# One program for both attention passes: features and finishes moved beside the matmuls, second pass by column halves

## The chip, the cores and the metric

The kernel runs on one core of one Trainium2 chip. The metric is the device time of one execution in microseconds. Every time below is from one profiled execution or from the timed runs of the kernel before.

## What is computed

Four blocks with residuals work on x (4096 tokens x 128 features) and a dense 4096 x 4096 adjacency matrix. The change touches the last two, cut here to what matters:

```python
x = x + gcn(layernorm(x), adj, W)
x = x + sliced_state_space_mixer(layernorm(x), ...)

def graph_attention(x, h0, a, temp, adj):
    e = leaky_relu(x @ a[:F] + (x @ a[F:]).T, 0.2)
    U = softmax(where(adj > 0, e, -9e15), axis=1)
    prop_u, rowsum = 0.5 * U @ x, sum(0.5 * U * U, axis=1)
    feat = prop_u - x * rowsum[:, None] + (1 - sigmoid(temp)[2]) * x
    feat = where(abs(feat) > 1e-6, abs(feat) - 1e-6, 0) * sign(feat)
    pu = U @ feat
    odd = feat - c3 * pu
    even = pu + odd * rowsum[:, None]
    return c1 * even + (1 - c1) * (c0 * odd + (1 - c0) * h0)
x = x + graph_attention(layernorm(x), h0, a, temp, adj)

def routed_mlp(x):      # every 64 tokens have one of 16 experts
    h = relu(x @ Wi.T + bi)
    for l in range(2):
        h = relu(h @ Ws[l].T + bs[l] + h @ Wr[l, e].T + br[l, e] + h)
    return h @ Wo.T + bo
x = x + routed_mlp(layernorm(x))
```

## The kernel before, in words

x lies in SBUF as 32 tiles of 128 tokens (`core.x`), and the mask of the adjacency matrix as 32 tiles of 128 x 4096 bytes (`core.mask`; the matrix is transposed, so a tile holds 128 source tokens and all 4096 targets). Each stage is one block in which TensorE, VectorE, ScalarE, GpSimd and SyncE (SP, which issues the loads) run their own hand-written program. They meet by semaphores. The order of instructions on each engine is the order of the code, and between two blocks all engines meet.

**First pass** (`propagate_first`, L1353). A unit is one tile of source tokens times one half of the targets, 64 units, half by half. ScalarE makes the raw weights from the row factors (L1394, `z`, a ring of 3 buffers of 2048 columns). VectorE adds and masks them (L1406, `scalar_tensor_tensor` of z with the mask, here called the product), then compares them (L1412, `lower`, bytes for the sums of squares). TensorE multiplies by x in f32, four matmuls of 512 columns each in two records, 8 records a unit (L1441), and after each pair of units adds the sums with 16 small fp8 matmuls (L1431). Half-way VectorE copies the sums (L1416), TensorE turns them, VectorE adds them up (L1350, L1351), and ScalarE copies the accumulators of half 0 (L1389).

**Features** (`features`, L1464), a block of its own: the second half's copies (L1502, L1515), then four groups of 8 tiles. For each TensorE turns the result (L1484), VectorE makes the reciprocals and row sums (L1526 to L1530), ScalarE scales x (L1507), VectorE subtracts, adds and thresholds (L1536 to L1545).

**Second pass** (`propagate_second`, L1549). A unit here is one source tile times 1024 targets, 128 units, tile by tile, so all eight banks of PSUM accumulate to the end. ScalarE makes `above` (L1604), VectorE the product (L1622), TensorE multiplies by the features (L1644). Beside this VectorE builds `rest` from x as it was, from h0 and from the features (L1629, L1634): SP loads all of the old x first (L1573, 2 MB) and h0 tile by tile (L1577). As tiles of the mask are used up, SP loads the experts' weights over them (L1764, 4 MB for each of two layers, and nine small loads, L1785). GpSimd adds the identity to the shared expert's weights (L1591) and adds these to all 16 routed experts with two accumulating DMAs (L1595).

**End of the attention** (`attention_finish`, L1652): for each of 8 banks ScalarE copies (L1667), TensorE turns (L1676), and VectorE combines with `rest` (L1689) and takes the statistics of the tokens (L1694).

**Experts** (`routed_mlp`, L1788): statistics of all tokens (L146 to L153), root, reciprocal, while GpSimd adds the output bias to x (L1842) and TensorE runs 12 warming matmuls (L2000). Then 32 steps, one for each tile t: SP picks the weights of two experts for each tile (L1859, ring of 4), TensorE runs layer 0, VectorE copies the rows (L1915), TensorE turns them back (L1986), ScalarE adds the bias (L1879), and the same for layer 1 a step later. Every fourth step VectorE normalises four tiles (L1907), and it finishes four with the residual (L1922), which GpSimd stores (L1846).

## Time and profile before

| What | us |
|---|---|
| Median of 3 timed runs (lowest, highest) | 1217.59 (1216.89, 1219.92) |
| The profiled execution, its own time | 1220.35 |
| Its span in the trace | 1218.6 |
| TensorE busy, share of the span | 1021.4, 84% |
| VectorE busy | 786.1, 65% |
| ScalarE busy | 596.0, 49% |
| Start of TensorE's first attention matmul | 519.6 |
| Start of the stage between the passes, by its window | 784.6 |
| Start of the second pass on TensorE | 823.0 |
| Start of the experts' first matmul | 1091.6 |

Times in the rows below count from the start of the span. A window row gives, for a stretch, the busy time and number of instructions of TensorE, of its weight loads, of VectorE, ScalarE and GpSimd, then the mean granted clock of TensorE (1.00 is 2.4 GHz, 0.50 is 1.2 GHz), the share of DMA time and GB/s. A timeline row has start, duration, engine, line, instruction, output and inputs; in square brackets stands how long the engine had been idle before it, and what ended that. Rows of several equal instructions are merged, with their count.

### The profile page before, as it was taken

To read this page: it belongs to the slowest core of one execution; us is meant where nothing else is said; L and a number is where in the kernel's file an instruction comes from. 1 tells how busy PE (TensorE), PEld (TensorE's weight loads), DVE (VectorE), ACT (ScalarE), POOL (GpSimd) and SP (SyncE) were. 2 spreads that over 40 slices of the span, in tenths; PEclk is the share of its full clock that TensorE was granted. 3 is DMA by queue.
4 is the path that set the end of the run, shared out by engine and by line. 5 is a ranking of instruction groups with operands and counts; after the bars stand their busy time and mean duration, and the time that the engine had idled before them with its cause. 6 is when DMAs were issued, how large, how long until landed. Compare 5 with 4: busy or idle time off the path is not lost. (4 is left out here: it accounts for less than half of the span.)

```text
span 1218.6 us, 12542 instructions
## 1 busy us (share of the span) xinstructions
PE 1021.4 (84%) x3992; PEld 503.1 (41%) x3992; DVE 786.1 (65%) x1221; ACT 596.0 (49%) x1080; POOL 40.8 (3%) x56
## 2 busy tenths in 40 slices
PE   1878889996798857399999999808999999759997
PEld 1333334443466646234443444403333333325654
DVE  4333444455797618898897988685888888763332
ACT  3434332214697312455555555334777777415654
POOL 0000000000000111000000000000000200020000
PEclk9999999999899879789999999957999999959999
DMA  8999999990723666000000000002031495036885
GB/s 292 419 420 420 420 417 421 414 348 18 221 104 129 243 212 228 31 1 1 1 1 1 1 1 1 0 5 75 9 149 42 148 189 104 1 138 235 308 298 196
DMA packets 73200, 202.86 MB, mean 166 GB/s; under 512 B 7030, under 2 KB 21270, under 8 KB 64695
## 3 DMA queue, kind: packets, MB, share of 16 engines
q1 hardware_dynamic: 66806, 186.28, 40.4%
q0 software_dynamic: 6336, 15.86, 6.0%
q8 instruction: 30, 0.49, 0.2%
q14 instruction: 28, 0.22, 0.1%
HBM read 141.30 MB, written 18.87 MB: 131 GB/s over the span
## 5 line engine op out<-in xcount | busy, mean ns | idle before, releaser
L426 PE MATMUL gcn_acc<-gcnp_cols,gcnp_y 128*128 128x512 f32 x512 | 230.2, 607 | 43.1 <-DMA gcnp_cols<-in_adjT 24.3
L1644 PE MATMUL att_acc<-att2p_z,keep_x 128*128 128x512 f32 x512 | 226.8, 606 | 30.2 <-DVE att2p_z L1622 30.1
L1441 PE MATMUL att_psum<-att1p_z,keep_x 128*128 128x512 f32 x512 | 231.3, 604 | 13.8 <-DVE att1p_z L1406 13.8
L1604 ACT ACTIVATE att2p_above<-attn_r_rows,attn_token 128x1024 f32<-128x1024 f32 x128 | 158.7, 1241 | 75.0 <-DVE att2p_z L1622 69.9
L1394 ACT ACTIVATE att1p_z<-attn_r_rows,attn_token 128x2048 f32<-128x2048 f32 x64 | 133.9, 2095 | 122.0 <-PE att_psum L1441 119.7
L1622 DVE SCALAR_TENSOR_TENSOR att2p_z<-att2p_above,attn_token,masked_mask 128x1024 f32<-128x1024 f32 x128 | 164.6, 1287 | 41.5 <-PE att_acc L1644 41.3
L426 PEld LDWEIGHTS gcn_acc<-gcnp_cols,gcnp_y 128*128 128x128 f32 x512 | 97.4, 194 | 175.2 <-issue 170.4
L1406 DVE SCALAR_TENSOR_TENSOR att1p_z<-att1p_z,attn_token,masked_mask 128x2048 f32<-128x2048 f32 x64 | 150.3, 2348 | 16.7 <-ACT att1p_z L1394 16.5
L1644 PEld LDWEIGHTS att_acc<-att2p_z,keep_x 128*128 128x128 f32 x512 | 89.8, 193 | 166.9 <-DVE att2p_z L1622 100.2
L1441 PEld LDWEIGHTS att_psum<-att1p_z,keep_x 128*128 128x128 f32 x512 | 95.5, 192 | 137.4 <-issue 120.6
L344 ACT ACTIVATE gcnp_rows<-gcnp_rows 128x1344 f32<-128x1344 f32 (+7 forms) x56 | 75.8, 1353 | 147.0 <-DMA gcnp_rows<-in_adj 146.7
L388 DVE TENSOR_SCALAR masked_mask<-gcnp_cols 128x2048 uint8<-128x2048 f32 x64 | 77.1, 1222 | 19.7 <-DMA gcnp_cols<-in_adjT 19.6
L1412 DVE TENSOR_SCALAR att1p_lower<-att1p_z,attn_token 128x2048 uint8<-128x2048 f32 x64 | 82.3, 1286 | 6.7
L1915 DVE COPY mlp_rows<-mlp_layer_ps 128x256 f32<-128x256 f32 x64 | 27.2, 425 | 87.8 <-PE mlp_layer_ps L1977 87.8
L1879 ACT ACTIVATE mlp_hT<-mlp_back_ps,mlp_bias 128x64 f32<-128x64 f32 x256 | 56.2, 329 | 40.0 <-PE mlp_back_ps L1986 39.3
L609 ACT ACTIVATE slig_e<-slig_logits,slig_neg_top 128x64 f32<-128x64 f32 x256 | 54.4, 372 | 6.8 <-DVE slig_neg_top L647 6.8
L1306 PE MATMUL scat_out_ps<-keep_wc,scat_swT 128*128 128x128 f32 x256 | 34.0, 298 | 16.5 <-DMA scat_swT<-swT_scratch 16.5
L1306 PEld LDWEIGHTS scat_out_ps<-keep_wc,scat_swT 128*128 128x128 f32 x256 | 33.6, 214 | 19.3 <-issue 17.5
L1977 PE MATMUL mlp_layer_ps<-mlp_picked,mlp_h0T 128*64 128x256 f32 x256 | 36.1, 405 | 3.6 <-DMA mlp_picked<-masked_mask 2.1
L692 PE MATMUL slig_logits<-keep_wc,slig_xnT 128*128 128x512 f32 x64 | 33.0, 640 | 3.7 <-ACT slig_xnT L602 3.7
L1977 PE MATMUL mlp_layer_ps<-mlp_picked,mlp_hT 128*64 128x256 f32 x256 | 35.6, 400 | 0.0
L700 PE MATMUL slig_gath<-slig_xn,slice_sw 128*128 128x128 f32 x256 | 33.0, 285 | 2.0 <-DVE slice_sw L656 2.0
(303 smaller groups left out, 910.7 us busy)
## 6 DMA issues: line engine op xcount, KB each, us to landing
gcnp_cols<-in_adjT SPq DMA_DIRECT2D x64, 1024.0 KB, 10.5
mlp_picked<-masked_mask SPq DMA_DIRECT2D x64, 512.0 KB, 3.5
scat_swT<-swT_scratch SPq DMA_DIRECT2D x16, 512.0 KB, 4.8
masked_mask<-in_L_ffn_WrT SPq DMA_DIRECT2D x2, 4096.0 KB, 13.3
masked_mask<-masked_mask POOLq DMA_DIRECT2D x2, 4096.0 KB, 38.3
gcnp_rows<-in_adj SPq DMA_DIRECT2D x12, 672.0 KB, 8.6
gcnp_rows<-in_adj SPq DMA_DIRECT2D x8, 928.0 KB, 9.9
gcnp_rows<-in_adj SPq DMA_DIRECT2D x8, 800.0 KB, 11.1
```

The lines of the kernel that those rows point to most:

```text
L344: nc.scalar.activation(rows[:, n % SLOTS, 0:hi - lo], rows[:, n % SLOTS, 0:hi - lo], ACT.Copy, accum_out=part_sum[:, t, k:k + 1]).then_inc ...
L388: nc.vector.tensor_scalar(core.mask[:, t, h * HALF:(h + 1) * HALF], cols[:, 2 * (t % 2) + k, :], 0.0, MARK, ALU.is_gt, ALU.mult).then_inc( ...
L426: last = nc.tensor.matmul(acc[:, c, :], y[:, t % 2, :], cols[:, 2 * (t % 2) + k // 4, (c % 4) * BANK:(c % 4 + 1) * BANK], start=t == 0, st ...
L1306: last = nc.tensor.matmul(out_ps[:, g % 2, q, :], swT[:, g % 2, q // 2, q % 2, k, :], core.way_back[:, k, :], start=k == 0, stop=k == 3)
L1394: nc.scalar.activation(z[:, n % RING, :], core.r_rows[:, half * HALF:(half + 1) * HALF], ACT.Relu, scale=core.token[:, j, LOW:LOW + 1], bi ...
L1406: nc.vector.scalar_tensor_tensor(out=zn, in0=zn, scalar=core.token[:, j, HIGH:HIGH + 1], in1=core.mask[:, j, half * HALF:(half + 1) * HALF ...
L1412: nc.vector.tensor_scalar(lower[:, at:at + HALF], zn, core.token[:, j, MARK_HIGH:MARK_HIGH + 1], MARK, ALU.is_gt, ALU.mult).then_inc(lower ...
L1441: last = nc.tensor.matmul(core.psum[:, ACC_BANKS[half][k], :], core.x[:, j, :], z[:, n % RING, k * BANK:(k + 1) * BANK], start=j == 0, sto ...
L1604: nc.scalar.activation(above[:, c % 2, :], core.r_rows[:, c * CHUNK:(c + 1) * CHUNK], ACT.Relu, scale=core.token[:, j, LOW:LOW + 1], bias= ...
L1622: nc.vector.scalar_tensor_tensor(out=z[:, c % 2, :], in0=above[:, c % 2, :], scalar=core.token[:, j, HIGH:HIGH + 1], in1=core.mask[:, j, c ...
L1644: last = nc.tensor.matmul(acc[:, 2 * c + k, :], core.x[:, j, :], z[:, c % 2, k * BANK:(k + 1) * BANK], start=j == 0, stop=j == NT - 1)
L1977: ins = mm(layer_ps[s * TOK:(s + 1) * TOK, l, 0:HID], h, picked[:, t % RING, s, l, k * HID:(k + 1) * HID], start=k == 0, stop=k == KH - 1)
```

## The change

The blocks of both passes and of the features become one, `attention_passes`, with 128 units of 2048 columns: pass 0 half 0, pass 0 half 1, pass 1 half 0, pass 1 half 1. In the new code `weigh` is the product and `compare` the comparison. The features are cut in four parts a group, and `MAKE_FEATURES` says at which units they stand: groups 0 and 1 from unit 43 and 51 (beside the first pass), 2 and 3 from unit 67 and 74 (beside the second). TensorE turns for them at `TURN_FEATURES`. As the second pass runs by halves, the result for the first 16 tiles is complete at unit 96 (`LAST_HALF`). ScalarE copies it, TensorE turns it, and VectorE finishes these tiles beside the last quarter (`finish_unit`: every 25/16 units from unit 101), with old x and h0 loaded in tiles. The other 16 tiles are copied and turned at the start of the experts and finished by VectorE inside their first 16 steps (`end_attention`), with their statistics. The warming matmuls, the stage of statistics of all tokens, and the full load of x are gone. The experts' weights go to the left half of all mask tiles, in pieces of 2 KB, and are loaded when the left half has been used for the last time, at unit 96.

```diff
+PASS = 2 * NT
+UNITS = 2 * PASS
+TURN_FEATURES = (NT + 4, NT + 18, PASS + 1, PASS + 8)
+MAKE_FEATURES = (NT + 11, NT + 19, PASS + 3, PASS + 10)
+LAST_HALF = PASS + NT
...
+    return LAST_HALF + 5 + 25 * t // 16
...
+            sp.wait_ge(z_ready, LAST_HALF)
+            for l in range(2):
+                sp.dma_start(core.w_routed[l], a["L1_ffn_WrT"][:, l].rearrange("p (e w) -> p e w", e=NE)).then_inc(core.weights_in[l], 16)
+            sp.wait_ge(sums_turned, 2)
+            for t in range(done_tiles):
+                if t == 4:
+                    sp.wait_ge(z_ready, LAST_HALF + SMALL_TILES)
+                    load_small_weights(core, sp)
...
+                if t >= 4:
+                    sp.wait_ge(old_used, t - 3)
+                sp.dma_start(old[:, t % 4, 0, :], x_tiles[t]).then_inc(old_in[t % 4], 16)
+                sp.dma_start(old[:, t % 4, 1, :], h0_tiles[t]).then_inc(old_in[t % 4], 16)
...
+                for u in range(4):
+                    if n == MAKE_FEATURES[u] + 2:
+                        scale(u, 0)
+                    if n == MAKE_FEATURES[u] + 3:
+                        scale(u, 4)
...
+            for n in range(UNITS):
+                weigh(n)
+                if n < PASS and n != NT + 1:
+                    if n == NT + 2:
+                        take_sums(0)
+                        compare(n - 1)
+                    compare(n)
+                if n == NT + 1:
+                    keep_sums(0)
+                if n == PASS + 1:
+                    keep_sums(1)
+                if n == PASS + 2:
+                    take_sums(1)
+                for u in range(4):
+                    if 0 <= n - MAKE_FEATURES[u] < 4:
+                        make_features(u, n - MAKE_FEATURES[u])
+                if n == MIX_WEIGHTS:
+                    mix_weights()
+                if n in finish_at:
+                    t = finish_at[n]
+                    xt, base = core.x[:, t, :], old[:, t % 4, 0, :]
+                    dve.wait_ge(old_in[t % 4], 32 * (t // 4 + 1))
+                    own(nc.vector.scalar_tensor_tensor(out=base, in0=old[:, t % 4, 1, :], scalar=core.k0[:, 1:2], in1=base, op0=ALU.mult, op1=ALU.add))
...
+                    own(nc.vector.bn_stats(core.stats[:, t, :], xt))
+                    nc.vector.bn_aggr(core.mv[:, t, :], core.stats[:, t, :]).then_inc(counted, 1)
...
+                if n in (LAST_HALF + 3, LAST_HALF + 4):
+                    pe.wait_ge(acc_copied, 12)
...
-            for k in range(WARM):
-                mm(layer_ps[:, 0, :], core.zeros_b[:, 0:P], core.zeros_b[:, :], start=True, stop=True)
+            pe.wait_ge(acc_copied, 2)
+            for g in range(4):
+                for q in range(4):
+                    ins = tr(psum[:, 4 + g, q * P:(q + 1) * P], core.acc_kept[:, g, q * P:(q + 1) * P], core.ident[:, :])
+                ins.then_inc(acc_turned, 1)
+            turn(0)
+            first(0)
...
+                if 1 <= t <= NT // 2:
+                    end_attention(t - 1)
```

**VectorE, features.** Before, in the block between the passes, one group stands by itself (`keep_inv_z` is the reciprocal, `att1f_first` a row sum):

```order
L1520 TENSOR_TENSOR att1f_squares<-attn_two,attn_r 128x32
L1521 TENSOR_TENSOR att1f_squares<-att1f_squares,attn_two 128x32
L1526 RECIPROCAL keep_inv_z<-att_psum 128x8
L1527 SCALAR_TENSOR_TENSOR keep_half_u<-att1f_squares,keep_inv_z 128x8
L1529 TENSOR_TENSOR keep_half_u<-keep_half_u,keep_inv_z 128x8
L1530 TENSOR_SCALAR att1f_share<-keep_half_u,keep_coef_rest 128x8
L1533 TENSOR_REDUCE att1f_first<-att_psum 128x8
L1534 TENSOR_TENSOR att1f_first<-att1f_first,keep_inv_z 128x8
L1536 TENSOR_TENSOR keep_x<-keep_x,att1f_first 128x8
L1539 SCALAR_TENSOR_TENSOR keep_x<-att_psum,keep_inv_z,keep_x 128x127 x8
L1544 TENSOR_SCALAR att1f_clamped<-keep_x 128x1024
L1545 TENSOR_TENSOR keep_x<-keep_x,att1f_clamped 128x1024
```

Now, from unit 43 on, the same group stands between the product (L1500) and the comparison (L1509) of the next units:

```order
L1533 RECIPROCAL keep_inv_z<-late_psum 128x8
L1534 SCALAR_TENSOR_TENSOR keep_half_u<-att_squares,keep_inv_z 128x8
L1536 TENSOR_TENSOR keep_half_u<-keep_half_u,keep_inv_z 128x8
L1537 TENSOR_SCALAR att_share<-keep_half_u,keep_coef_rest 128x8
L1500 SCALAR_TENSOR_TENSOR att_z<-att_z,attn_token,masked_mask 128x2048
L1509 TENSOR_SCALAR att_lower<-att_z,attn_token 128x2048
L1540 TENSOR_REDUCE att_first<-late_psum 128x8
L1541 TENSOR_TENSOR att_first<-att_first,keep_inv_z 128x8
L1500 SCALAR_TENSOR_TENSOR att_z<-att_z,attn_token,masked_mask 128x2048
L1509 TENSOR_SCALAR att_lower<-att_z,attn_token 128x2048
L1546 TENSOR_TENSOR keep_x<-keep_x,att_first 128x4
L1549 SCALAR_TENSOR_TENSOR keep_x<-late_psum,keep_inv_z,keep_x 128x127 x4
```

TensorE's matmuls of unit 44 and later wait for products that now stand behind these instructions.

**SP, loads of the second pass.** Before, the h0 tiles go first and each 4 MB load (L1764) stands by itself among them:

```order
L1573 DMA att_rest<-x_scratch 128x32x128
L1577 DMA att2p_h<-in_L_gnn_h 128x128 x10
L1764 DMA masked_mask<-in_L_ffn_WrT 128x8192
L1577 DMA att2p_h<-in_L_gnn_h 128x128 x8
L1764 DMA masked_mask<-in_L_ffn_WrT 128x8192
L1577 DMA att2p_h<-in_L_gnn_h 128x128 x3
L1785 DMA masked_mask<-in_L_ffn_WiT 128x256
```

Now both weight loads are issued first, and old x (L1432) and h0 (L1433) of four tiles behind them, then the nine small loads:

```order
L1418 DMA masked_mask<-in_L_ffn_WrT 128x16x512 x2
L1432 DMA att_lower<-x_scratch 128x128
L1433 DMA att_lower<-in_L_gnn_h 128x128
L1432 DMA att_lower<-x_scratch 128x128
L1433 DMA att_lower<-in_L_gnn_h 128x128
```

What VectorE needs for its first finish is behind 8 MB on this queue.

**VectorE, experts.** Before, from the first reciprocal on, the copies of rows (L1915) stand with little between them:

```order
L1932 RECIPROCAL mlp_rstd<-mlp_root 128x32
L1907 TENSOR_SCALAR mlp_xn<-keep_x,mlp_mean,mlp_rstd 128x128 x4
L1935 COPY mlp_bias<-mlp_layer_ps 128x256
L1915 COPY mlp_rows<-mlp_layer_ps 128x256
L1907 TENSOR_SCALAR mlp_xn<-keep_x,mlp_mean,mlp_rstd 128x128 x4
L1915 COPY mlp_rows<-mlp_layer_ps 128x256 x7
L1907 TENSOR_SCALAR mlp_xn<-keep_x,mlp_mean,mlp_rstd 128x128 x4
L1915 COPY mlp_rows<-mlp_layer_ps 128x256 x5
```

Now, from the copy of the bias on, five instructions that finish a tile of the attention (L1915 to L1922 of the new code) stand between the copy of layer 0's rows and that of layer 1's (L1901):

```order
L1936 COPY mlp_bias<-late_psum 128x256
L1901 COPY mlp_rows<-late_psum 128x256
L1893 TENSOR_SCALAR mlp_xn<-keep_x,late_mv,late_rstd 128x128 x4
L1901 COPY mlp_rows<-late_psum 128x256
L1915 SCALAR_TENSOR_TENSOR masked_mask<-masked_mask,late_k 128x128
L1916 SCALAR_TENSOR_TENSOR keep_x<-keep_x,late_gamma,masked_mask 128x128
L1919 SCALAR_TENSOR_TENSOR keep_x<-masked_mask,keep_mu,keep_x 128x128
L1921 BN_STATS keep_stats<-keep_x 128x6
L1922 BN_AGGR late_mv<-keep_stats 128x2
L1901 COPY mlp_rows<-late_psum 128x256 x2
```

The second copy, for which TensorE's turn of layer 1 waits, is behind them.

## Rows read from the trace of the kernel before

**Rows 1.** Costliest groups of the page (part 5): busy, mean ns, idle before, releaser.

```profile
L1412 DVE TENSOR_SCALAR att1p_lower<-att1p_z,attn_token 128x2048 uint8<-128x2048 f32 x64 | 82.3, 1286 | 6.7
```

**Rows 2.** Windows by stage: us, busy us of each engine, granted clock, DMA.

```profile
784.60:823.00 38.40, 5.86 (x40) 4.99 (x40) 30.25 (x89) 14.06 (x36) 0.00 (x0) 0.58 0.03 6
...
905.00:940.00 35.00, 35.00 (x83) 13.83 (x82) 28.91 (x31) 25.48 (x21) 0.00 (x0) 1.00 0.03 10
...
1053.60:1075.00 21.40, 4.58 (x32) 3.35 (x32) 16.97 (x64) 4.34 (x8) 0.00 (x0) 0.74 0.00 1
1075.00:1091.60 16.60, 10.83 (x28) 5.09 (x29) 9.44 (x16) 3.38 (x5) 8.60 (x9) 0.60 0.68 253
1091.60:1120.00 28.40, 27.18 (x160) 14.98 (x160) 8.16 (x22) 12.89 (x52) 0.43 (x1) 0.82 0.49 182
```

**Rows 3.** Timeline of the first pass: start, duration, engine, instruction.

```profile
624.81 2.35 DVE L1406 SCALAR_TENSOR_TENSOR att1p_z<-att1p_z,attn_token,masked_mask 128x2048 f32<-128x2048 f32 x1 [0.63 <-ACT att1p_z L1394]
...
626.97 7.13 PE L1441 MATMUL att_psum<-att1p_z,keep_x 128*128 128x512 f32 x16
...
651.06 3.70 PE L1441 MATMUL att_psum<-att1p_z,keep_x 128*128 128x512 f32 x8
...
663.47 7.13 PE L1441 MATMUL att_psum<-att1p_z,keep_x 128*128 128x512 f32 x16
```

**Rows 4.** Timeline of the stage between the passes.

```profile
788.31 0.21 DVE L1526 RECIPROCAL keep_inv_z<-att_psum 128x8 f32<-128x8 f32 x1
...
791.83 0.17 DVE L1536 TENSOR_TENSOR keep_x<-keep_x,att1f_first 128x8 f32<-128x8 f32 x1 [1.07 <-ACT keep_x L1507]
...
796.19 0.21 DVE L1526 RECIPROCAL keep_inv_z<-att_psum 128x8 f32<-128x8 f32 x1
...
783.62 0.38 PE L1431 MATMUL att_psum<-masked_mask,attn_weigh 128*3 128x512 fp8e4 x1
...
787.67 1.04 PE L1484 MATMUL att_psum<-keep_ident,att1f_acc_kept 128*128 128x128 f32 x8
```

**Rows 5.** Timeline of the second pass.

```profile
823.04 6.41 PE L1644 MATMUL att_acc<-att2p_z,keep_x 128*128 128x512 f32 x8 [26.91 <-DVE att2p_z L1622]
...
831.01 0.35 DVE L1629 SCALAR_TENSOR_TENSOR att_rest<-att2p_h,att2p_k,att_rest 128x128 f32<-128x128 f32 x1 [6.82 <-DMA att2p_h<-in_L_gnn_h]
...
885.66 0.34 DVE L1634 SCALAR_TENSOR_TENSOR att_rest<-keep_x,att2p_gamma,att_rest 128x128 f32<-128x128 f32 x1
...
892.53 0.34 DVE L1634 SCALAR_TENSOR_TENSOR att_rest<-keep_x,att2p_gamma,att_rest 128x128 f32<-128x128 f32 x1
...
1049.60 3.60 PE L1644 MATMUL att_acc<-att2p_z,keep_x 128*128 128x512 f32 x8
```

**Rows 6.** Timeline from the end of the second pass to the experts.

```profile
1053.98 1.09 ACT L1667 ACTIVATE attd_evac<-att_acc 128x512 f32 x2 [4.98 <-PEq L1671]
...
1075.05 0.21 DVE L146 TENSOR_TENSOR mlp_mean<-keep_stats 128x32 f32<-128x32 f32 x1 [0.30 <-PEq L1659]
1075.30 1.01 DVE L147 TENSOR_TENSOR keep_stats<-keep_stats 128x32 f32<-128x32 f32 x1
...
1086.38 3.78 PE L1963 MATMUL mlp_first_ps<-mlp_xnT,masked_mask 128*128 128x512 f32 x4 [0.69 <-ACT mlp_xnT L1866]
```

**Rows 7.** The page, part 2 (rate by slice) and part 6 (DMA issues, us to landing).

```profile
GB/s 292 419 420 420 420 417 421 414 348 18 221 104 129 243 212 228 31 1 1 1 1 1 1 1 1 0 5 75 9 149 42 148 189 104 1 138 235 308 298 196
...
masked_mask<-in_L_ffn_WrT SPq DMA_DIRECT2D x2, 4096.0 KB, 13.3
masked_mask<-masked_mask POOLq DMA_DIRECT2D x2, 4096.0 KB, 38.3
```

**Rows 8.** Timeline of VectorE inside the experts.

```profile
1109.92 0.42 DVE L1915 COPY mlp_rows<-mlp_layer_ps 128x256 f32<-128x256 f32 x1 [0.44 <-PE mlp_layer_ps L1977]
1110.27 1.11 DVE L1907 TENSOR_SCALAR mlp_xn<-keep_x,mlp_mean,mlp_rstd 128x128 f32<-128x128 f32 x4
1111.97 0.42 DVE L1915 COPY mlp_rows<-mlp_layer_ps 128x256 f32<-128x256 f32 x1 [0.60 <-PE mlp_layer_ps L1977]
```

More of the change, by code:

```diff
@@ L1381, in _ @@
+            for n in range(UNITS):
+                p, half, j = where(n)
                 if n == RING:
@@ L1896, in _ @@
                     first(t // U + 1)
+                if t % U == 2 and 1 <= t // U <= groups // 2:
+                    roots(t // U - 1)
         @block.vector
```

575 lines of the change are left out of this document (265 added, 310 removed).

## The prediction

> **What bounds the kernel now.** I read the page's costliest groups first, then the windows by stage, then the timeline of each stage that the change touches, the DMA part last. They and the timeline show what VectorE pays for one unit of the first pass, 2048 columns of one row tile: 1286 ns for the comparison [rows 1] and 2.35 us for the product [rows 3]. The windows show where TensorE is the limit and where it isn't [rows 2]: inside the second pass it is busy 35.00 of 35.00 us at full clock, but between the passes 5.86 of 38.40 us, behind the second pass 4.58 of 21.40, and in the lead-in of the experts 10.83 of 16.60 at a granted clock of 0.60, which is the 1.2 GHz level for most of that time. The change attacks these gaps. So the sum has two parts: the gaps that go, and what their work costs where it now stands, beside TensorE's matmuls.
>
> **1. The stage between the passes goes.** The last matmuls of the first pass start at 783.62 and take 0.38 us [rows 4], so it ends at 784.0; the second pass starts at 823.04 [rows 5]. Gone: 39.0 us.
>
> **2. The second pass starts hot.** In its middle the same VectorE instruction of two successive tiles stands 6.87 us apart (885.66 and 892.53), and a tile is two units of the new size, so a unit is 3.435 us and 64 of them 219.8 us. The trace has 823.04 to 1053.2, 230.2 us [rows 5]. The difference is half clock at the start and VectorE waiting 6.82 us for a 64 KB h0 tile that was issued behind the 2 MB load of x. The new program has no idle TensorE ahead of the pass and no such load. Gone: 10.4 us. ScalarE (one 2048-column instruction instead of two of 1024) is no limit.
>
> **3. TensorE's share of the moved work.** One block of 8 transposes takes 1.04 us by its row, of which some 0.95 are issue [rows 4]. Behind the second half of the first pass come five such blocks (sums, four turns of features) and two more for the first half of the second result: 7 x 0.95 = +6.6 us, none of it covered, since TensorE is full.
>
> **4. The middle of the first pass.** Three pairs of units lie between 626.97 and 651.06, so a pair takes 8.03 us, but the one in which the half changes took 12.41 (651.06 to 663.47) [rows 3], 4.4 too long. VectorE copied the sums and then stood until TensorE had turned them, with the next product queued behind. Now it makes one more product before the copy and one before it adds the sums. An estimate from these durations, counted from TensorE's 651.06: the product of unit 33 ends by 651.3, the copy of the sums (as long as a comparison) by 652.5, the turn by 655.5, unit 34's product by 656.8 and the comparison of unit 33 by 659.2, when TensorE wants it at 659.4. What stays is the transposes and zeroing, 1.4 us. Gone: 3.0 us.
>
> **5. Features beside the first pass, the dearest addition.** One group of 8 tiles takes VectorE from 788.31 to 796.19, less 1.07 us in which it waited for ScalarE [rows 4]: 6.8, and some 0.4 for the finer cut, so 7.2 us. The pair is 8.03 us long and VectorE needs 2 x 3.65 of it, so it has 0.37 us to spare in a unit. Its lead over TensorE is what counts: the product that starts at 624.81 ends at 627.16, TensorE takes it at 626.97 + 3.43 = 630.40, a lead of 3.2 us [rows 3]. Group 0 is spread over four units: 7.2 - 4 x 0.37 = 5.7, less the lead 3.2, leaves 2.5 us that TensorE waits. Four units later group 1 follows with a lead of 4 x 0.37 + 0.95 (a turn) = 2.4: 3.3 us. Together +5.8. Bounds: 0 if the lead is that of the even units (4.2) and everything overlaps, 11 if each group stops TensorE for all but its spare time. I take the walk, since both ends contradict a row.
>
> **6. Features beside the second pass.** Without the comparison VectorE has 3.43 - 2.35 = 1.08 us to spare in a unit. Copy and adding of the second sums (2.4 us) plus group 2 are 9.6 us over six units against 6.5 + 3.2 of lead; group 3 is 7.2 against 4.3 + 3.2. +0.5 us. The tiles are due at units 80 and 88, six and more units later.
>
> **7. Finishing 16 tiles beside the last quarter.** Three products of 128 x 128 at 0.35 us [rows 5] and two statistics of the same width, at most as much: 1.6 us a tile, bounds 1.2 and 1.75. A tile stands every 25/16 units, which have 1.69 us to spare. Balanced, with nothing over; I put +1 us (0 to 5).
>
> **8. Weights ahead of the tiles on SP's queue.** Both 4 MB loads are now issued at once, some 6.6 us before TensorE starts unit 96 (call that S), and the x and h0 tiles of the finish stand behind them. One such load took 13.3 us alone [rows 7]; two take 20 (8.4 MB at the 420 GB/s that the page shows at most [rows 7]) to 26.6, so tile 0 lands at S + 15 to S + 22. VectorE wants it at S + 15 and can wait until S + 18.4 before TensorE feels it. +1 us, bounds 0 and 4. What the row shows is the 6.82 us wait in [rows 5], a 64 KB load behind 2 MB. The Trainium skill (DMA: Bandwidth & Descriptors, Queues, rings and completion order) says that a DMA engine takes descriptors of a ring in order; the trace agrees. By that rule the term is 0 to 4 us as above; if small loads were let past large ones it would be 0 and the sum 1 us less.
>
> **9. From the second pass to the first expert matmul.** Now 1053.2, where the last row of [rows 5] ends, to 1091.6, where the last window of [rows 2] begins with the first expert matmul, 38.4 us. New: 0.8 to enter (ScalarE began at 1053.98) and 1.25 to copy two banks (1.09 by the same row [rows 6], VectorE at once with ScalarE), 16 transposes 2.1 (twice [rows 4]), the turn of the normalised tiles 0.7, its copy 0.7, the first layer 1.9 (half of its 3.78 us [rows 6], which ran at 1.2 GHz), the bias and its copies 1.6: 9.1, and 0.9 for GpSimd. Why that: GpSimd adds biases there, and beside it a VectorE instruction of 0.21 us took 1.01 [rows 6]. Sum 10.0, gone 28.4; at 1.2 GHz it would be 13. By the Trainium skill (SBUF — State Buffer, Who interferes with whom) a two-input VectorE instruction contends with GpSimd's reads; that would also touch the products of term 7 while GpSimd adds the identity, by that page an estimate of 2 us more.
>
> **10. The experts start hotter.** Their first 28.4 us had a mean clock of 0.82 [rows 2], so some 10 us at half speed, worth up to 5. Gone: 3.5.
>
> **11. Sixteen tiles finished inside the experts.** VectorE idles from 1110.27 (the end of the copy at 1109.92) to 1111.97 in each step, 1.7 us [rows 8]; 1.6 us of finish fit. In every fourth step a normalisation of 1.11 us stands there as well; the overflow of 1 us reaches TensorE with 0.75: 4 x 0.75 = +3.0. The cover is thin: 0.2 us more on a tile would show 16 times.
>
> **The sum** against the profiled execution: -39.0 - 10.4 + 6.6 - 3.0 + 5.8 + 0.5 + 1 + 1 - 28.4 - 3.5 + 3.0 = -66.4. Its span 1218.6 becomes 1152.2. That execution took 1220.35 us; the median of the three runs is 1217.59, so the time in runs like these is 1217.59 - 66.4 = 1151.2.
>
> **The rivals.**
> **A, VectorE becomes the bound in places** (0.24). For: terms 5, 7 and 11 have no slack left. If a finish costs 2.1 instead of 1.6, the last quarter loses 16 x 0.5 = 8, and the experts 12 x 0.4 = 5: 1164. Against: the finishing products of [rows 5] all take 0.34 to 0.35 us, and waiting for the one before costs next to nothing between 788.31 and 796.19.
> **B, the weights hold up the finish** (0.10): both loads at the slow end and half as much again, because each partition's 32 KB are now 16 pieces of 2 KB: 40 us, the tile lands at S + 34, TensorE waits 15.6 us: 1166. Against: the accumulating copies move the same 2 KB pieces already, beside full-speed work.
> **C, the clock falls** between second pass and experts (0.08). The trace shows it fallen in the features' gap (0.58 on average [rows 2]) and partly behind the second pass (0.74). The new gap has pauses of 1 to 1.6 us. Then terms 9 and 10 lose 3 + 3.5: 1158.
> **D, slower than before** (0.03). SP starts the experts' copies only when both accumulating copies have landed. Those start at about S + 28, the pass ends at S + 117: 89 us of cover. Their median to landing is 38.3 [rows 7], the mean of the two, so the later is near 51 if the first took half of that. At 3.05 times this (155 us) the experts start 66 us late and the whole gain is gone; at 3.5 times they start 90 late: 1241. For it speaks only that the destination is now strided; against it that source, size and piece stay.
> **E, more is hidden than I count** (0.13): term 5 at its lower bound, 8 and 11 at 0: 1141.
> **The change does less than it says**: everything moved stops TensorE for its full length. 28.8 us of features (6.3 counted) and 25.6 of finishes in each of two places (1 and 3 counted) add 70: 1221, no change (0.02).
> The forecast itself has 0.40.
>
> **Numbers.** Predicted 1151. Low 1138 takes in E and 3 us for my rounding; high 1172 takes in A, B and C. Outside are D, the full stall and the tails. A difference of 0.3% (3.7 us) is what a measurement of this kernel can tell from none. Faster: all but D and the full stall, 0.95; within it 0.02; slower 0.03.
>
> **What the new profile would show.** Right: a first pass of some 268 us and a second of some 228, a PEclk of 9 without a break from unit 0 to the experts; TensorE's waits for VectorE's product 2 to 4 us in all at units 44 to 47 and again at 52 to 55; first expert matmul 10 us behind the last of the pass; DMA waits before the first finish under 8 us. Wrong: VectorE busy over 95% in the last quarter with TensorE waiting at each tile (A); a long wait of VectorE for the x or h0 tile (B); a clock of 0.5 to 0.7 in the first 10 us of the experts (C); SP waiting for the accumulation (D).

## The result, and the profile after

The changed kernel takes 1156.41 us (median of 4 runs, 1154.1 to 1160.5) where the kernel before takes 1217.24 (median of 4 runs): a ratio of 0.9495, 95% interval 0.9464 to 0.9526, 61 us less. The forecast was 1151, range 1138 to 1172. The profiled execution took 1160.50 us, the slowest of the four; its span is 1158.7 where the sum had 1152.2. Of all executions in this document one, of busy_wait below, was far slower (1262.77 us at a granted clock of 0.83); it is left out of the ratios and of the spreads below.

The page of the changed kernel begins like this (parts 1 and 2, 40 slices of 29 us, and two lines of part 6, the DMA issues):

```profile
PE 1006.4 (87%) x3976; PEld 505.4 (44%) x3980; DVE 780.4 (67%) x1205; ACT 571.0 (49%) x1020; POOL 41.4 (4%) x56
...
DVE  4334444443699562979989899998876699846632
...
PEclk9999999999899897959999999999999999979999
...
GB/s 285 420 419 420 419 417 420 420 384 170 121 154 119 158 263 211 192 10 1 1 1 1 1 1 0 1 1 1 0 1 3 341 172 227 15 161 292 299 298 186
...
masked_mask<-in_L_ffn_WrT SPq DMA_DIRECT2D x2, 4096.0 KB, 20.2
masked_mask<-masked_mask POOLq DMA_DIRECT2D x2, 4096.0 KB, 39.0
```

Through the attention (517 to 1018 us, from the 19th slice to the 35th) the clock row stands at 9 without a break, as forecast; the 7 behind it is the lead-in and the start of the experts. The burst of 341 GB/s is the two weight loads, which now take 20.2 us to land instead of 13.3 [rows 7]. The accumulation takes 39.0 us, as before (38.3).

The windows of the same stages as in [rows 2] (start of the second pass; last quarter at its weight loads; rest of the pass; lead-in of the experts; their first 28.4 us):

```profile
787.90:823.00 35.10, 34.61 (x102) 16.57 (x99) 30.15 (x45) 23.72 (x21) 0.00 (x0) 1.00 0.00 0
905.00:940.00 35.00, 32.70 (x85) 15.00 (x84) 25.48 (x29) 18.77 (x10) 6.19 (x6) 0.95 0.88 256
940.00:1010.00 70.00, 70.00 (x165) 31.02 (x164) 64.02 (x81) 43.20 (x22) 0.00 (x0) 1.00 0.75 147
1018.10:1030.60 12.50, 7.50 (x35) 4.77 (x34) 7.18 (x10) 3.92 (x5) 5.07 (x5) 0.82 0.72 270
1030.60:1059.00 28.40, 26.64 (x160) 14.76 (x160) 16.58 (x52) 12.88 (x52) 0.24 (x1) 0.84 0.55 207
```

The second pass starts with TensorE busy 34.61 of 35.10 us at full clock. From 940 to 1010 TensorE is busy throughout while VectorE finishes tiles in the same microseconds: what the finishes cost there is nothing. From its first attention matmul to the second pass the kernel takes 270.4 us and from there to the end of the attention 230.2, where the forecast's signs were some 268 and 228. Three places are worse than forecast, and they hold the 6.5 us by which the span missed: the features of group 1, the weight loads, and the lead-in, where the clock is 0.82, and 0.84 behind it.

**Group 1 of the features** (timeline, TensorE's waits for the product and VectorE's wait for the turn):

```profile
712.96 3.70 PE L1651 MATMUL late_psum<-att_z,keep_x 128*128 128x512 f32 x8 [2.60 <-DVE att_z L1500]
...
738.87 3.70 PE L1651 MATMUL late_psum<-att_z,keep_x 128*128 128x512 f32 x8 [0.68 <-DVE att_z L1500]
...
744.95 3.70 PE L1651 MATMUL late_psum<-att_z,keep_x 128*128 128x512 f32 x8 [1.41 <-DVE att_z L1500]
751.24 3.70 PE L1651 MATMUL late_psum<-att_z,keep_x 128*128 128x512 f32 x8 [2.60 <-DVE att_z L1500]
...
730.26 0.17 DVE L1532 COPY keep_x<-attn_x 128x8 f32<-128x8 f32 x1 [1.35 <-PE late_psum L1632]
```

Group 0 costs TensorE 2.60 us (forecast 2.5). Group 1 costs 0.68, 1.41 and 2.60, together 4.7 (forecast 3.3): VectorE reached its first part 1.35 us before TensorE had turned the sums for it. The eight matmuls behind each wait take 3.70 us, the time at full clock.

**The weight loads** (timeline of SP's queue, VectorE and TensorE):

```profile
896.49 5.95 SPq L1418 DMA_DIRECT2D masked_mask<-in_L_ffn_WrT  x2
902.50 10.71 SPq L1432 DMA_DIRECT2D att_lower<-x_scratch  x1
913.24 0.64 SPq L1433 DMA_DIRECT2D att_lower<-in_L_gnn_h  x1
...
922.84 0.35 DVE L1593 SCALAR_TENSOR_TENSOR att_lower<-att_lower,late_k 128x128 f32<-128x128 f32 x1 [5.77 <-DMA att_lower<-in_L_gnn_h]
...
926.91 11.40 PE L1651 MATMUL late_psum<-att_z,keep_x 128*128 128x512 f32 x22 [2.30 <-DVE att_z L1500]
```

The 64 KB tile behind 8 MB was held in its issue for 10.71 us, VectorE waited 5.77 us for it, TensorE 2.30 us for VectorE. Behind that wait 22 matmuls took 11.40 us; at the usual 0.43 each they take 9.6, so the low clock (0.95 in the window) cost another 1.8. This low clock is of this execution: in the eight other profiles with the same order of loads TensorE waits 1.4 to 2.5 us here, in two pieces, and the eight matmuls behind the first take 3.70 us, as at full clock.

**The lead-in** (timeline; the forecast's contention term came from the 1.01 us instruction in [rows 6]):

```profile
1018.81 4.95 POOL L1810 TENSOR_TENSOR masked_mask<-keep_x,masked_mask 128x512 f32<-128x512 f32 x4
...
1019.85 3.99 DVE L1893 TENSOR_SCALAR mlp_xn<-keep_x,late_mv,late_rstd 128x128 f32<-128x128 f32 x4
1019.99 1.73 PEld L2005 LDWEIGHTS late_psum<-keep_ident,masked_mask 128*128 128x128 f32 x16 [2.68 <-DVE masked_mask L1926]
...
1023.90 0.65 PE L1958 MATMUL late_psum<-keep_ident,mlp_xn 128*128 128x128 f32 x4 [1.95 <-DVE mlp_xn L1893]
...
1025.24 2.93 PE L1966 MATMUL late_psum<-mlp_xnT,masked_mask 128*128 128x512 f32 x4 [0.69 <-ACT mlp_xnT L1840]
...
1028.10 1.97 PE L2014 MATMUL late_psum<-mlp_chosen,masked_mask 17*128 17x64 f32 x8
...
1030.58 1.97 PE L1980 MATMUL late_psum<-mlp_picked,mlp_h0T 128*64 128x256 f32 x8 [0.52 <-DVE mlp_bias L1936]
```

VectorE normalises the first four tiles in 3.99 us, beside GpSimd's adds of the output bias; further on the same four instructions take 1.11. TensorE waits 1.95 us for that. Then its clock falls: the eight expert matmuls take 1.97 us, the same ones 1.08 at full clock (busy_wait, below).

### The profile page after: what moved, and what is told of

Its sections match the earlier page's. It is cut to its first block and busy times, and to the rows that moved or that the text cites. A ratio compares the mean times of both kernels' runs of the same rounds, so it can differ in the third digit from the quotient of the medians.

```text
span 1158.7 us, 12225 instructions
## 1 busy us (share of the span) xinstructions
PE 1006.4 (87%) x3976; PEld 505.4 (44%) x3980; DVE 780.4 (67%) x1205; ACT 571.0 (49%) x1020; POOL 41.4 (4%) x56
## 5 line engine op out<-in xcount | busy, mean ns | idle before, releaser
L1651 PE MATMUL late_psum<-att_z,keep_x 128*128 128x512 f32 x1024 | 454.8, 600 | 21.7 <-DVE att_z L1500 21.7
L1486 ACT ACTIVATE att_z<-attn_r_rows,attn_token 128x2048 f32<-128x2048 f32 x128 | 267.8, 2095 | 204.8 <-PE late_psum L1651 202.5
L1500 DVE SCALAR_TENSOR_TENSOR att_z<-att_z,attn_token,masked_mask 128x2048 f32<-128x2048 f32 x128 | 299.6, 2345 | 45.7 <-ACT att_z L1486 44.2
L1651 PEld LDWEIGHTS late_psum<-att_z,keep_x 128*128 128x128 f32 x1024 | 192.0, 191 | 266.8 <-issue 235.8
L1509 DVE TENSOR_SCALAR att_lower<-att_z,attn_token 128x2048 uint8<-128x2048 f32 x64 | 82.2, 1286 | 6.5
L1853 ACT ACTIVATE mlp_hT<-late_psum,mlp_bias 128x64 f32<-128x64 f32 x256 | 56.3, 329 | 41.7 <-PE late_psum L1989 41.4
L1901 DVE COPY mlp_rows<-late_psum 128x256 f32<-128x256 f32 x64 | 26.7, 423 | 57.2 <-PE late_psum L1980 56.9
L1980 PE MATMUL late_psum<-mlp_picked,mlp_h0T 128*64 128x256 f32 x256 | 35.7, 402 | 1.3 <-DMA mlp_picked<-masked_mask 0.7
L1980 PE MATMUL late_psum<-mlp_picked,mlp_hT 128*64 128x256 f32 x256 | 35.6, 400 | 0.0
L1617 PE MATMUL late_psum<-att_lower,attn_weigh 128*6 128x512 fp8e4 x256 | 33.1, 379 | 0.0
L1617 PE MATMUL late_psum<-masked_mask,attn_weigh 128*3 128x512 fp8e4 x256 | 33.0, 379 | 0.0
## 6 DMA issues: line engine op xcount, KB each, us to landing
masked_mask<-in_L_ffn_WrT SPq DMA_DIRECT2D x2, 4096.0 KB, 20.2
```

What stands on the lines that cost most here:

```text
L1486: nc.scalar.activation(z[:, n % RING, :], core.r_rows[:, half * HALF:(half + 1) * HALF], ACT.Relu, scale=core.token[:, j, LOW:LOW + 1], bi ...
L1500: nc.vector.scalar_tensor_tensor(out=zn, in0=zn, scalar=core.token[:, j, HIGH:HIGH + 1], in1=core.mask[:, j, half * HALF:(half + 1) * HALF ...
L1509: nc.vector.tensor_scalar(lower[:, at:at + HALF], z[:, n % RING, :], core.token[:, j, MARK_HIGH:MARK_HIGH + 1], MARK, ALU.is_gt, ALU.mult) ...
L1617: last = nc.tensor.matmul(core.psum[at:at + w.shape[1], SUM_BANKS[half][k // 2], :], w, byte.bitcast(F8), start=False, stop=j == NT - 1)
L1651: last = nc.tensor.matmul(core.psum[:, ACC_BANKS[p][half][k], :], core.x[:, j, :], z[:, n % RING, k * BANK:(k + 1) * BANK], start=j == 0, ...
L1853: ins = nc.scalar.activation(hT[l][:, t % 2, k, part], back_ps[:, l, k * P + s * TOK:k * P + (s + 1) * TOK], ACT.Relu, bias=bias[:, l, k, ...
```

## The experiments

The time of one changed kernel varies over 2 to 12 us between executions, as much as each of these edits is worth and mostly more than the 3.7 us that the forecast took for the limit. So they are read by the stages of one profiled execution each; the medians stand beside them. The first four kernels below the change ran on one chip, the next four on a second and the last four on a third, each beside the kernel before; across these groups the ratios compare better than the medians. **Attention** is from the first attention matmul to the end of the last, **lead-in** from there to the first expert matmul, **first group** from there to VectorE's first output (the res tile), **rest** to its last output. All are differences of rows of the timelines, in us.

| Kernel | normalising of tiles 0 to 3 | attention | lead-in | first group | rest | median | ratio to before, 95% |
|---|---|---|---|---|---|---|---|
| the change | 3.99 | 500.6 | 12.44 | 27.19 | 96.1 | 1156.41 | 0.9495 (0.9464 to 0.9526) |
| bias_later | 1.10 | 498.0 | 8.48 | 28.18 | 95.7 | 1162.61 | 0.9555 (0.9530 to 0.9580) |
| busy_wait | 4.00 | 499.3 | 10.63 | 23.47 | 97.0 | 1161.35 | 0.9538 (0.9506 to 0.9570) |
| both_lead | 1.11 | 498.6 | 10.19 | 27.09 | 96.6 | 1162.07 | 0.9551 (0.9523 to 0.9578) |
| tiles_first | 4.00 | 496.3 | 10.63 | 26.35 | 96.6 | 1156.32 | 0.9510 (0.9479 to 0.9540) |
| turn_sooner | 4.00 | 498.5 | 13.31 | 26.07 | 96.8 | 1159.65 | 0.9529 (0.9509 to 0.9549) |
| features_between | 4.00 | 507.1 | 10.64 | 23.47 | 96.0 | 1160.80 | 0.9545 (0.9528 to 0.9561) |
| light_finish | 4.00 | 499.2 | 13.87 | 27.80 | 93.0 | 1158.32 | 0.9501 (0.9469 to 0.9533) |
| together | 1.11 | 496.2 | 10.19 | 26.94 | 95.7 | 1156.94 | 0.9513 (0.9495 to 0.9531) |
| adds_apart | 1.11 | 498.5 | 8.48 | 26.36 | 95.5 | 1153.46 | 0.9472 (0.9439 to 0.9506) |
| spread | 4.00 | 496.7 | 12.13 | 26.27 | 95.9 | 1155.43 | 0.9467 (0.9439 to 0.9495) |
| best_busy | 1.11 | 492.9 | 8.47 | 24.49 | 96.5 | 1146.72 | 0.9424 (0.9390 to 0.9457) |
| best_plain | 1.11 | 493.0 | 8.47 | 24.49 | 96.4 | 1146.53 | 0.9407 (0.9382 to 0.9431) |

**GpSimd's adds moved behind the biases (bias_later).**

```diff
+            pool.wait_ge(bias_ready, 1)
             for g in range(half):
                 add_bias(g)
```

> GpSimd's four bias adds (4.95 us, 1018.81 to 1023.8) start only when the chosen biases are copied (1030.1), so VectorE normalises the first four tiles alone. Theory CONTENTION (the 3.99 us of that normalising, against 1.10 where VectorE is alone, come from the adds beside it): the normalising is back at about 1.1 us, TensorE's turn of the normalised tiles starts right behind its 16 transposes at 1022.0 instead of 1023.90, and the time falls by 1.9 us, to about 1154.5. If the clock falls only because of that wait, some 3 us more. Theory CLOCK alone (the wait costs nothing, what costs is the low clock that the gaps bring): the normalising stays near 4 us and the time within 1 us.

The normalising took 1.10 us and the lead-in 8.48. TensorE now turns the normalised tiles right behind the 16 transposes:

```profile
1017.69 1.97 PE L2006 MATMUL late_psum<-keep_ident,masked_mask 128*128 128x128 f32 x16 [1.86 <-DVE masked_mask L1927]
1019.49 0.60 PE L1959 MATMUL late_psum<-keep_ident,mlp_xn 128*128 128x128 f32 x4
...
1024.34 4.94 POOL L1810 TENSOR_TENSOR masked_mask<-keep_x,masked_mask 128x512 f32<-128x512 f32 x4 [7.81 <-DVE mlp_bias L1937]
...
1025.78 3.84 DVE L1894 TENSOR_SCALAR mlp_xn<-keep_x,late_mv,late_rstd 128x128 f32<-128x128 f32 x4
...
1030.01 0.69 PE L1990 MATMUL late_psum<-keep_ident,mlp_rows 128*128 128x128 f32 x2 [1.50 <-DVE mlp_rows L1902]
```

Contention is shown for the lead-in, and it came back one stage later: the adds now ran beside the second normalising, which took 3.84 us, and the first group took 28.18 us, the longest of all. The median is not the expected 1154.5 but 1162.61, 6 us above the change's, though the profiled execution (1154.91) is the fastest of the five and 5.6 us below that of the change. What made the other four take 1160 to 1164 us isn't known, since they left no profile; the same holds for busy_wait and both_lead, whose profiled executions are 9.0 and 3.3 us below their medians. The lead-in separates well: at full clock it is 10.63 or 10.64 us with the adds beside it (busy_wait, tiles_first, features_between) and 8.47 or 8.48 without them (four kernels), so they cost 2.15 us.

**Matmuls of zeros in TensorE's waits (busy_wait), and both edits (both_lead).**

```diff
+            keep_busy(8)
             turn(0)
+            keep_busy(3)
             first(0)
...
             ins.then_inc(bias_done, 1)
+            keep_busy(2)
             pe.wait_ge(bias_ready, 1)
```

> TensorE multiplies zeros into a free PSUM bank in three of its waits between the second pass and the experts (8, 3 and 2 matmuls of 128x512 in bf16). Theory CLOCK: the stretch 1025 to 1039.4 runs at 2.4 GHz: the two first layers 1.8 instead of 2.93 us, the eight bias products about 1.2 instead of 1.97, and the first three tiles' expert matmuls at 1.2 instead of 1.97 us a group; together 4 to 6 us, time about 1151.5. The normalising still takes 4 us. Theory CONTENTION alone: the waits stay as long and the time is the same to 1 us, or longer by the matmuls that do not fit (0.5 us).

> The two edits together, and six more matmuls of zeros ahead of the sixteen transposes (the wait of 1.85 us there). Both theories, each for its own part: 1.9 + 4 to 6 us less, about 1149.5. If the clock had fallen only because of the normalising's wait, this one equals bias_later with its 3 us.

In the profile of busy_wait the clock stays up in lead-in and first group (windows):

```profile
1014.50:1025.10 10.60, 8.49 (x46) 4.92 (x45) 7.18 (x10) 3.92 (x5) 5.07 (x5) 1.00 0.69 258
1025.10:1053.00 27.90, 26.15 (x185) 15.14 (x186) 18.28 (x57) 15.69 (x63) 2.13 (x2) 1.00 0.74 270
```

Lead-in and first group are 34.1 us together, 5.5 less than in the change: that is what the low clock costs there. But it is not shown that the zeros kept the clock up: features_between has no such matmul, and in its profile the same two stages are 10.64 and 23.47, to 0.01 us those of busy_wait; and the median of busy_wait, 1161.35, is not shorter than the change's. In both_lead the eight matmuls behind the transposes stood where there was no longer a wait and delayed the turn of the tiles by 1.7 us (10.19 less 8.48), and the clock fell a little later. That edit missed its forecast of 1149.5 by 12.6 us.

**The tiles ahead of the weights (tiles_first).**

```diff
+            sp.wait_ge(sums_turned, 2)
             sp.wait_ge(z_ready, LAST_HALF)
-            for l in range(2):
-                sp.dma_start(core.w_routed[l], ...)
-            sp.wait_ge(sums_turned, 2)
             for t in range(done_tiles):
+                if t == 4:
+                    for l in range(2):
+                        sp.dma_start(core.w_routed[l], ...)
```

> SP sends the first four tiles' old rows ahead of the two loads of the expert weights, not behind them. Theory QUEUE (the issue at 902.50 that was held for 10.71 us, and the 5.77 us that VectorE waited for these rows at 922.84, are what TensorE's 2.30 us at 926.91 come from): both waits are gone, the time falls by 2.3 us and by what the low clock behind the wait costs (0.8 us for 15 matmuls in 8.40 us, where 17 took 7.13 elsewhere): about 1153.5 to 1154. Rival: VectorE is behind there from the finishing itself, the wait for the rows only takes the place of its own work: below 0.5 us.

Neither VectorE nor TensorE waits there any more:

```profile
898.98 0.34 SPq L1433 DMA_DIRECT2D att_lower<-x_scratch  x1
...
919.42 0.35 DVE L1594 SCALAR_TENSOR_TENSOR att_lower<-att_lower,late_k 128x128 f32<-128x128 f32 x1
...
923.44 14.76 PE L1652 MATMUL late_psum<-att_z,keep_x 128*128 128x512 f32 x34
```

The attention takes 496.3 us, 4.3 less than in the change and 1.8 to 3.0 less than in bias_later, both_lead and busy_wait, which ran beside it and kept the old order (498.0, 498.6, 499.3; VectorE waited 4.55 to 5.23 us in their profiles, TensorE 1.4 to 2.3). Of the 4.3 us some 1.8 are the low clock of the change's own execution, so 2.5 are left for the wait itself. Its median is 5.0 to 6.3 us below the three, more than the stage explains, but above the expected 1154 and level with the change's; and the intervals overlap. The queue theory is shown by the stage, the rival excluded.

**The turn of group 1 three units earlier (turn_sooner).**

```diff
-TURN_FEATURES = (NT + 4, NT + 18, PASS + 1, PASS + 8)
+TURN_FEATURES = (NT + 4, NT + 15, PASS + 1, PASS + 8)
```

> TensorE turns group 1 of the kept sums after unit 47 of the pass, not after unit 50. Theory VECTOR-BOUND (from 693 to 752 us VectorE's 3.65 us a unit and its 14.6 us for two groups of features set the pace, so each us that it waits there is TensorE's too): VectorE's wait of 1.35 us for the turn at 730.26 is gone, TensorE's three waits fall from 4.7 to 3.3 us, the time by 1.35 us to 1155. Rival: the buffers take the wait up: same to 0.4 us.

```profile
742.07 3.70 PE L1651 MATMUL late_psum<-att_z,keep_x 128*128 128x512 f32 x8 [0.97 <-DVE att_z L1500]
748.36 5.26 PE L1651 MATMUL late_psum<-att_z,keep_x 128*128 128x512 f32 x8 [2.60 <-DVE att_z L1500]
```

TensorE's waits for group 1 fell from 4.7 to 3.57 us, near the forecast. But the first pass did not get shorter (270.5 us, 270.4 in the change), nor the attention against the kernels with the old turn (498.0 to 499.3): the eight matmuls behind the last wait took 5.26 us instead of 3.70. The clock took back what the wait gave. The kernel with all four edits (together) shows the same at its place (5.18 us). The median is 1159.65 where 1155 was expected.

**The features of groups 0 and 1 between the passes (features_between)**, which undoes the overlap of term 5.

```diff
-TURN_FEATURES = (NT + 4, NT + 18, PASS + 1, PASS + 8)
+TURN_FEATURES = (PASS - 1, PASS - 1, PASS + 1, PASS + 8)
...
+                if n == PASS:
+                    for u in range(2):
+                        for part in range(4):
+                            make_features(u, part)
```

> Undoes term 5: groups 0 and 1 of the features are made in one go between the passes (TensorE's two turns after its last unit of the first pass), not beside the first pass. Theory VECTOR-BOUND: the first pass loses its waits of 7.2 us on TensorE and its turns of 2 us, and between the passes come 1.0 + 7.3 + 1.0 + 7.3 us and a few crossings between engines, some 17 us, less what is ready by then (VectorE was ahead by up to 2 units there), and 1.5 to 3 us of low clock behind the gap: time longer by 9 to 13 us, 1165 to 1169. Rival (the features cost TensorE the same wherever they stand, VectorE being the bound): longer by 3 us at most.

```profile
778.59 0.17 DVE L1536 COPY keep_x<-attn_x 128x8 f32<-128x8 f32 x1 [5.39 <-PE late_psum L1640]
...
784.86 1.97 PE L1640 MATMUL late_psum<-keep_ident,att_acc_kept 128*128 128x128 f32 x8 [6.38 <-DVEq L1557]
...
793.30 5.47 PE L1659 MATMUL late_psum<-att_z,keep_x 128*128 128x512 f32 x8 [6.47 <-DVEq L1557]
```

TensorE stands 6.38 and 6.47 us, and restarts at low clock (5.47 us for 3.70). The attention takes 507.1 us, 6.5 to 9.1 longer than where the features stand beside the pass (498.0 to 500.6). That is less than the 9 to 13 us expected and well above the rival's 3, so the VectorE-bound theory holds with its price: 7.3 us of waits in small pieces against 12.9 in two. The median, 1160.80, is 4.4 above the change's and misses the expected 1165. The profiled execution, also 1160.80, is only 0.3 above the change's, because it kept its clock up in the lead-in and the first group, which gives back 5.5 us of the stage's loss.

**Lighter finishes inside the experts (light_finish).**

```diff
-                own(nc.vector.scalar_tensor_tensor(out=base, in0=core.old_h[:, g, q, :], ...
-                own(nc.vector.scalar_tensor_tensor(out=xt, in0=xt, ...
-                own(nc.vector.scalar_tensor_tensor(out=xt, in0=core.acc_turned[:, g, q * P:(q + 1) * P], ...
```

> Leaves out, for the sixteen tiles that are finished inside the experts, the three multiply-adds of the end (rows of x, h0 and the turned sums), and keeps their mean and variance. About 1.05 of 1.6 us a tile less on VectorE. Theory A (term 11 as forecast: 3 us of TensorE's time go to these finishes): 2 to 3 us less, 1153.5 to 1154.5. Theory B (VectorE has room inside the experts, only the steps with a normalising stall): 0.3 to 1.2 us less.

The rest took 93.0 us where the other kernels have 95.5 to 97.0: 2.5 to 4 us, theory A. The median, 1158.32, shows none of it (expected 1153.5 to 1154.5). TensorE's waits for VectorE's rows in the change stand in the step of a normalising, as forecast, and in the profile of light_finish none of the four is there:

```profile
1051.92 0.44 PE L1989 MATMUL late_psum<-keep_ident,mlp_rows 128*128 128x128 f32 x2 [0.54 <-DVE mlp_rows L1901]
...
1066.68 0.44 PE L1989 MATMUL late_psum<-keep_ident,mlp_rows 128*128 128x128 f32 x2 [0.54 <-DVE mlp_rows L1901]
1081.88 0.44 PE L1989 MATMUL late_psum<-keep_ident,mlp_rows 128*128 128x128 f32 x2 [0.76 <-DVE mlp_rows L1901]
1096.84 0.44 PE L1989 MATMUL late_psum<-keep_ident,mlp_rows 128*128 128x128 f32 x2 [0.75 <-DVE mlp_rows L1901]
```

**All four edits (together).** It is both_lead, tiles_first and turn_sooner in one.

> The bias adds later, the matmuls of zeros, the tiles' rows ahead of the weights, and the turn of group 1 sooner, all four. If the parts do not touch each other: 1.9 + 5 + 2.5 + 1.35 = 10.8 us less, about 1145.7. If only the waits count and the clock comes back on its own: 5.8 us less, about 1150.6.

It took 1156.94 us, so by the median nothing of the 10.8 expected us came. The attention has the gain of the queue (496.2), the eight misplaced matmuls take 1.7 us of the lead-in, the adds stand beside the second normalising (3.85 us), and the turn brought its dip of the clock. The four stages sum to 629.0 us, 7.3 less than in the profile of the change, but tiles_first alone has 629.8: the other three edits added nothing that can be seen.

**The adds behind the second normalising (adds_apart).**

```diff
+            pool.wait_ge(normed, 2)
             for g in range(half):
                 add_bias(g)
```

> GpSimd's four bias adds start when the second group of tiles has been normalised, so they run beside neither of the first two normalisings. Theory CONTENTION: both normalisings take 1.1 us; from the last attention matmul to the first expert matmul 8.5 us (as in the run with the adds behind the biases), where 10.6 to 12.4 were measured with the adds beside them; from there to the first finished group 23.5 us if the clock stays, 26.5 if it falls for 10 us. Rival (the waits on TensorE bring the low clock whatever is moved): the lead-in 10.5 or more again.

The lead-in is 8.48 as forecast, both normalisings 1.11. But the adds still hit something:

```profile
1027.95 5.04 POOL L1810 TENSOR_TENSOR masked_mask<-keep_x,masked_mask 128x512 f32<-128x512 f32 x4 [10.45 <-DVE mlp_xn L1894]
...
1029.88 0.71 DVE L1916 SCALAR_TENSOR_TENSOR masked_mask<-masked_mask,late_k 128x128 f32<-128x128 f32 x1
1030.62 1.24 DVE L1917 SCALAR_TENSOR_TENSOR keep_x<-keep_x,late_gamma,masked_mask 128x128 f32<-128x128 f32 x1
1031.90 1.24 DVE L1920 SCALAR_TENSOR_TENSOR keep_x<-masked_mask,keep_mu,keep_x 128x128 f32<-128x128 f32 x1
1033.17 0.29 DVE L1922 BATCH_NORM_STATS2 keep_stats<-keep_x 128x6 f32<-128x128 f32 x1
```

The multiply-adds of a finish, 0.35 us each, take up to 1.24 beside GpSimd; the statistics do not change. In best_plain, below, which has the same adds at full clock, that costs TensorE a wait of 1.22 us, against 1.95 for the normalising. The Trainium skill (SBUF — State Buffer, Who interferes with whom) says that VectorE and GpSimd share one pair of ports; the trace agrees for these two forms.

**The parts of the features three units apart (spread).**

```diff
-TURN_FEATURES = (NT + 4, NT + 18, PASS + 1, PASS + 8)
-MAKE_FEATURES = (NT + 11, NT + 19, PASS + 3, PASS + 10)
+TURN_FEATURES = (NT + 4, NT + 21, PASS + 1, PASS + 8)
+MAKE_FEATURES = (NT + 11, NT + 22, PASS + 3, PASS + 10)
+PART_AT = ((0, 3, 6, 9), (0, 3, 6, 8), (0, 1, 2, 3), (0, 1, 2, 3))
...
-                    if 0 <= n - MAKE_FEATURES[u] < 4:
-                        make_features(u, n - MAKE_FEATURES[u])
+                    if n - MAKE_FEATURES[u] in PART_AT[u]:
+                        make_features(u, PART_AT[u].index(n - MAKE_FEATURES[u]))
```

> The four parts of feature groups 0 and 1 stand at units 43, 46, 49, 52 and 54, 57, 60, 62 of the first pass, not at four units in a row each. Theory VECTOR-BOUND with a slack of 0.36 us a unit and a buffer of about 2 units: TensorE waits about 14.6 - 19 x 0.36 - 2.9 = 4.9 us instead of 7.3, in small pieces; from the first attention matmul to the second pass 268 us where 270.4 were measured. If the waits are too short for the low clock, another 1.5 us. Rival: the pieces only move past the end of the pass, where the buffer is then empty: 270 us again.

```profile
735.82 3.70 PE L1652 MATMUL late_psum<-att_z,keep_x 128*128 128x512 f32 x8 [0.56 <-DVE att_z L1501]
...
745.12 3.70 PE L1652 MATMUL late_psum<-att_z,keep_x 128*128 128x512 f32 x8 [0.17 <-DVE att_z L1501]
...
770.92 3.70 PE L1652 MATMUL late_psum<-att_z,keep_x 128*128 128x512 f32 x8 [1.43 <-DVE att_z L1501]
...
780.87 3.70 PE L1652 MATMUL late_psum<-att_z,keep_x 128*128 128x512 f32 x8 [1.65 <-DVE att_z L1501]
```

Group 1, with its turn, also stands three units later. The waits are 3.8 us instead of 7.3, and no matmul behind one is slow. TensorE starts the second pass 267.8 us after the first attention matmul (785.46 and 517.62), where the change needs 270.4: the forecast of 268, and the rival is out. (The waits fell by 3.5 us and the pass by 2.6; TensorE's busy time in it is 1.0 longer, 264.0 for 263.0.) The whole attention takes 496.7 us, 1.3 to 2.6 less than in five kernels that keep the schedule and had a full clock behind the tiles' wait (498.0 to 499.3).

**The three sound edits in one (best_plain), and with matmuls of zeros (best_busy).**

> Tiles' rows ahead of the weights, the features spread, the adds behind the second normalising, and matmuls of zeros in the waits of the lead-in that bound no one (6, 3 and 2). If the parts add up: attention 494 (from 500.6), lead-in 8.6 (from 12.4), to the first finished group 23.5 (from 27.2): 14 us less than the change, 1144. If the low clock comes somewhere all the same: 3 us more, 1147.

> The same without the matmuls of zeros. Theory CLOCK (the waits of the lead-in bring 10 us at 1.2 GHz at the start of the experts): to the first finished group 26.5 us, 3 us more than with them. Rival (with the shorter normalising the waits no longer suffice for that): 23.5 us, the same.

The parts added up this time: attention 492.9 and 493.0, lead-in 8.47, first group 24.49 (23.5 and the 1 us of the multiply-adds beside GpSimd's adds). Both forecasts of 1144 and 1147 were near: 1146.72 and 1146.53 us. best_plain has a ratio of 0.9407 (0.9382 to 0.9431), its interval below that of the change: about 10 us faster than the change. Neither profile shows a low clock at the start of the experts, and the matmuls of zeros bring nothing: theory CLOCK is out for this version, as far as one profile of each and equal medians can tell. But its rival, that the shorter waits no longer suffice for a low clock, isn't shown either: adds_apart has the same lead-in of 8.48 us and a low clock behind it (26.36).

## Why the prediction was right or wrong

The time fell in the range, 5 us above the point. The mechanism was right: the gaps went for the price in the sum, and the miss lies in terms 5, 8, 9 and 10. By the steps of the sum, in the profiled execution:

- **Terms 1 and 2** (stage between the passes, hot start) are right: the second pass starts at 787.96, TensorE busy and at full clock.
- **Terms 3 and 4** are right: a unit pair still takes 8.03 us, and the pair in which the half changes takes 9.33 (648.15 to 657.48) instead of 12.41 [rows 3], 3.1 less for 3.0.
- **Term 5** was 1.5 too small (7.3 for 5.8). The walk was right for group 0 (2.60 for 2.5). For group 1 it took VectorE's lead as all available, and left out that TensorE, being behind, is late with the turn VectorE needs: the 1.35 us of VectorE's wait. Undoing the overlap cost 6.5 to 9.1 us, spreading it saved waits of 3.5 us.
- **Term 6** was forecast at 0.5, though its own working left nothing over (9.6 us against 9.7), and measured 1.0 (0.49 at group 2, 0.50 at group 3). **Term 7** is near 0 from 940 on.
- **Term 8** was forecast at +1 (0 to 4) with the tile landing at S + 15 to S + 22; it landed at S + 21.4 (922.84, S being 901.4), which by the forecast's own walk is 3.0 us of TensorE's wait, and with the low clock behind it the term was 2.3 + 1.8 = 4.1, its upper bound. The step that failed was the choice of +1 where the walk gave 0 to 3.6, and to price a wait of TensorE without what its clock does behind it. In the eight other profiles with this order VectorE's wait was 4.55 to 5.47 us, TensorE's 1.4 to 2.5 at full clock; there the term lies inside the walk's 0 to 3.6. The contention that term 9 feared for the products of term 7 (an estimate of 2 us, with no working shown, while GpSimd adds the identity) was 0.27 us: one product took 0.55 and one 0.42 instead of 0.35.
- **Term 9** was forecast at 10.0 and measured 12.44. Without GpSimd it had 9.1, measured 8.48. The contention was the mis-sized term: 0.9 forecast, 2.15 measured; the price was taken from one row of 0.21 us that took 1.01 [rows 6], as a single loss of 0.8, while the loss runs over all four instructions for as long as the adds run. The remaining 1.8 us is the low clock.
- **Term 10** gave nothing: the first store comes 28.2 us behind the first expert matmul, before 28.0. At full clock the stage to the first group is 23.47 us (busy_wait, features_between) and was 26.97 in the kernel before, so the forecast 3.5 had the right size; but the clock fell, to 0.54 in the first 10 us of the experts. This is rival C (chance 0.08), which was named with 1158 for the two terms; the profiled execution is that case. It was given too little: the forecast itself named pauses of 1 to 1.6 us in the new lead-in (they were 1.85, 1.95 and 0.69), and the clock fell in the lead-in or the first group in nine of the thirteen profiles of changed kernels.
- **Term 11** was forecast at 3.0; the four waits behind normalisings, 0.54, 0.54, 0.76 and 0.75, sum to 2.6 (the first of them before the first group is out), and the light finish saves 2.5 to 4. Against the kernel before only 1 us shows (first to last store 96.0 for 95.1), because TensorE waits 0.72 us for picked weights where it waited 2.11.
- **Upstream**, where nothing was changed, the first attention matmul starts at 517.53 for 519.6, 2.1 us earlier. It varies from 515.2 to 520.3 between the profiles, so it is no part of the change, and the 2.1 us that it takes off the miss are luck.

Together: -2.1, +4.5 on the attention (500.6 for 496.1), +2.4 on the lead-in and +1.6 in the experts (128.1 for 126.5) make 6.4 of the 6.5 us. Rivals A, B, D and E did not come: no wait at each tile, the tile at S + 21 and not S + 34, SP not held by the accumulation, and terms 5 and 8 not at their lower bounds.
